# One block's tail reordered on four engines: modulation product, traces, layer norm and the next block's first weights

## The chip, the cores and the metric

The kernel runs on one core of one Trainium2 chip. The metric is the device time of one execution in microseconds. The profiled execution is one of these; its span goes from the first to the last instruction.

## The reference, cut to what matters

The input is x of shape (2, 2048, 512) in f32. Four residual layers follow one another; the kernel has folded the first two into one 512 x 512 matrix and a bias per sequence.

```python
x = x + L0(x)    # one of 64 matrices, chosen per sequence
x = x + L1(x)    # low rank update, chosen per sequence
x = x + L2(x)    # two gated feed-forwards: the sequence's expert and a shared one, blended by two weights
x = x + L3(x)
# L3:
ctx = causal_ema(x, tau_ctx)                                # h = alpha * h + x, along the sequence
wg = sigmoid(x @ Wg[:, :512].T + ctx @ Wg[:, 512:].T + bg)
gated = x * wg
h1 = gelu(x @ Wn1.T + bn1)
mod = 0.5 + sigmoid(h1 @ Wn2.T + bn2)                       # two modulations
traces = causal_ema(gated * mod_d, tau_d)                   # for d = 0, 1
temporal = sum over d of traces_d * blend_d
gate = sigmoid(temporal @ Wtemp.T + btemp)
soma = gelu(x @ Wsoma.T + bsoma)
out = (soma * gate) @ Wout.T
return layernorm(out) * gamma + beta
```

Every matrix product is made of three fp32r products: an operand is split into a high part (a copy into fp32r, on ScalarE) and a low part (value minus high part, on VectorE or POOL). The function `three` issues them.

## The kernel before, in words

**Blocks and halves.** The 4096 tokens are worked in four blocks of 1024, each in two halves (h = 0, 1) of 512 tokens. Channels lie on the partitions, in KT = 4 tiles of 128 (index m or k). Block 0 and block 3 are written out by `body(0, True)` and `body(NBLK - 1, False)`, blocks 1 and 2 run in a loop. `nxt` is true where another block follows: its first steps are then issued inside the tail of this one.

**Feed-forward.** Steps q = 0 to 15 (`quad`) take one weight pair each: raw_a, raw_b (two up matrices, s = 0, 1) and raw_c (down matrix). SyncE loads them (`up_weight`, `down_weight`, `loads`, L293 to L345). POOL combines four quarters of an up matrix into three further operands (`combine`, L441, eight subtractions and sums for both s). ScalarE makes the high part (`up_hi`, `down_hi`), POOL the low part (`up_rest` L453, `down_rest` L462). A pass `up(s, blk, q)` on TensorE (L633) has seven products, in PSUM banks X0 to X3, then X0 to X2 again; before X0 is used again ScalarE copies it out (`copy_first`, L952). VectorE adds them up (`sums`), ScalarE applies gelu, and `down` follows a step later. In `quad(q)` of step 0, ScalarE's order is: copy, down_hi, four gelus, up_hi(0, 1), copy, two high parts, up_hi(1, 1), two high parts; step 1 then begins with its own copy of X0.

**Tail.** The orders are written out by hand, one list per engine, held together by semaphores.
- TensorE (L733 to L834), for each half: soma product (weights slot a), first half of the gate sum (slot b), hidden product n1, second half of the gate sum from the context (slot c, four tiles m, each 12 matmuls), and the modulation product (two banks of three matmuls), which waits for `h1_lo_ready` and `soma_ready`. Then temporal(0), z2_rows(0), out_rows(0), the next block's category(0), temporal(1), category(1), z2_rows(1), out_rows(1). Here temporal is the product with Wtemp, and out_rows the one with Wout. category(0) writes the PSUM banks that the layer norm of half 0 reads; it waits for x_lo of the next block and, tile by tile, for `scaled_ready`. temporal(1) waits for `tp_lo_ready` of all four tiles and for `result_ready` of half 0.
- VectorE: `z2_half` blends the two feed-forwards (L1482) and makes z_lo (L1477); `contexts` scans, `context_rest` makes c_lo; `hidden_rest` (L1506) makes the low part of h1; `gated` (L1511) is the gate sum; a trace is `trace_inputs` (two L1520), `trace_scans` (two L1528) and `trace_sum` (L1534, L1535 for the carry); `temporal_rest` (L1547) gives tp_lo. `soma_gate` (L1554) and `u_rest` (L1558) feed out_rows. `layer_norm` (L1561 to L1580) has five instructions on VectorE and a reciprocal root on POOL (`inverse_std`, L481); its L1572 frees the PSUM row (scaled), its L1579 writes the result. `x_lo` (L1231), `z_rest` and `combos` (L1233) make the next block's operands.
- ScalarE: high parts, gelu and tanh in the order of L1118 to L1165; `modulations(1)` waits for all trace sums of half 0.
- POOL: combine for the next block right after the last step, then the reciprocal roots with up_rest(0) of the next block between the halves.
- SyncE: the tail's weights, the next x, and the eight stores of results (L403 to L408), then the next block's loads.

The first product of the next block waits for rows of the layer norm of half 1: X0, X1, X2, X3 for scaled 1, 2, 3, 4.

Of the kernel before, what the change touches and what calls it, by code (L numbers as in the profile page):

```python
# [65 lines left out]
def build(nc, t, out):  # L66
    ctx = ExitStack()
    with ctx:
# [179 lines left out]
        def _(sp):  # L248
# [84 lines left out]
            def body(blk, nxt):  # L333
# [24 lines left out]
                else:  # L358
                    with sp.Fori(1, QF) as q:
                        loads(q, mine, 0)  # L360
# [41 lines left out]

                for h in range(HV):  # L403
                    for i in range(TT):
                        sp.wait_ge(ids_loaded, IDS)
                        sp.wait_ge(result_ready, blk * (HV * TT) + h * TT + i + 1)
                        sp.dma_start(out[bass.ds(row, 1), bass.ds(j * BLK + (h * TT + i) * P, P), :].rearrange("a p n -> (a p) n"),
                                     wide[:, CTX_IN + i, :]).then_inc(stored[i], ONE_DMA)  # L408
# [11 lines left out]
        def _(pool):  # L420
# [71 lines left out]
            def body(blk, nxt):  # L492

                def quad(q, side):
                    if not (isinstance(q, int) and q == NQ - 1):
                        combine(0, blk, q + 1)
                    down_rest(blk, q, side)
                    if isinstance(q, int) and q == NQ - 1:
                        for order, i in ((1, 0), (2, 2), (3, 1), (4, 3)):
                            low(blk, q, order, i)  # L500
                        return
                    up_rest(0, blk, q + 1)
                    combine(1, blk, q + 1)
                    if isinstance(blk, int) and blk == 0 and 1 <= q <= 2 * PRE:
# [16 lines left out]
                quad(NQ - 1, 1)  # L521
                if nxt:
                    combine(0, blk + 1, 0)
                    combine(1, blk + 1, 0)
# [15 lines left out]
        def _(pe):  # L540
# [147 lines left out]
            def body(blk, nxt):  # L688
# [44 lines left out]
                for h in range(HV):  # L733
# [36 lines left out]
                    for m in range(KT):  # L770
                        for k in range(KT):
                            mm = three(ps[:, WG_BANK + m, :], weight(2, k, m), (c_hi[:, k, :], c_lo[:, k, :]), first=False, last=(k == KT - 1))
                        mm.then_inc(wg_done, 1)

                    pe.wait_ge(h1_lo_ready, blk * HV + (h + 1))
                    pe.wait_ge(soma_ready, per_tile + (h * KT + KT))
                    for d in range(NT):
                        three(ps[:, MOD_BANK + d, :], (n2_hi[:, d, :], n2_lo[:, d, :]), (p_hi[:, 0, :], p_lo[:, 0, :])).then_inc(mod_done, 1)

# [63 lines left out]
        def _(act):  # L843
# [88 lines left out]
            def body(blk, nxt):  # L932
# [136 lines left out]

                def gates(h):  # L1070
                    for m in range(KT):
                        if m == 1:
# [51 lines left out]
                hidden(0)  # L1124
                gates(0)
                modulations(0)
                ctx_parts(1)
                temporal_part(0, 0)
# [5 lines left out]
                hidden(1)  # L1134
                gates(1)
                modulations(1)
                temp_gate(0, 0)
                temporal_part(1, 0)
# [9 lines left out]
                for m in range(1, KT):  # L1148
                    temporal_part(1, m)
                z2_beta(1)  # L1150
                if nxt:
                    act.wait_ge(ln_in_done, blk * (HV * TT) + TT)
                    x_hi(1, blk + 1)
                    z_tiles(0, blk + 1)
                    z_parts(blk + 1)
# [18 lines left out]
        def _(dve):  # L1174
# [58 lines left out]
            def combos(blk, norm=lambda i: None):  # L1233
# [26 lines left out]
                def low(*which):  # L1260
                    for j, k in which:
                        rest(t_sum(j, k), t_parts(j, k))
# [16 lines left out]
                last_sum(1, 7)  # L1279
                low((T4, 0), (T2, 0), (T2, 1), (T3, 0), (T3, 1))  # L1280
                for i in range(2):
                    norm(i)
                low((T4, 1),)
                norm(2)
                z_low(2)
                norm(3)
                z_low(3)

# [45 lines left out]
            def body(blk, nxt):  # L1334
# [172 lines left out]

                def gated(h):
                    for m in range(KT):
                        dve.wait_ge(wg_tanh, per_tile + (h * KT + m + 1))  # L1510
                        dve.scalar_tensor_tensor(wide[:, m, :], act2[:, m % 2, :], 1.0, tile(acc[:, 0], m, h), ALU.add, ALU.mult).then_inc(gated_ready, 1)  # L1511

# [76 lines left out]
                hidden_rest(0)  # L1589
                gated(0)  # L1590
                context_rest(1)
                traces(0, 0)
                for m in range(1, KT):
                    traces(0, m, lambda: temporal_rest(0, m - 1))
                temporal_rest(0, KT - 1)
                hidden_rest(1)
                gated(1)

                traces(1, 0)
                soma_gate(0, 0)  # L1600
                trace_inputs(1, 1)
                for m in range(1, KT):
                    if m == KT - 1:
                        trace_scans(1, 1)
                    soma_gate(0, m)
                    u_rest(0, m - 1)
                u_rest(0, KT - 1)
                temporal_rest(1, 0)
                trace_sum(1, 1)
                traces(1, 2, lambda: temporal_rest(1, 1))  # L1610
                if nxt:
                    x_lo(0, blk + 1)
                    for i in range(TT):
                        layer_norm(0, i)
                traces(1, 3, lambda: temporal_rest(1, 2))
                temporal_rest(1, 3)
                if not nxt:
                    for i in range(TT):
                        layer_norm(0, i)
                if nxt:  # L1620
                    x_lo(1, blk + 1)
                soma_gate(1, 0)
# [63 lines left out]
```

## Time and profile before

| | |
|---|---|
| median of 3 runs | 2597.93 us (2596.91 to 2599.93) |
| profiled execution | 2599.05 us |
| its span | 2597.2 us |
| TensorE busy | 2529.3 us (97%), 11184 matmuls |
| VectorE busy | 1658.9 us (64%) |
| POOL busy | 1547.8 us (60%) |
| ScalarE busy | 967.4 us (37%) |
| mean granted clock | 0.995 |

Busy time is a union of instruction spans. TensorE's matmuls are pipelined, so that a matmul of 128 x 512 shows 0.39 us and the next starts after 0.23; a wait of 0.2 us can hide in the modelled ends. In a timeline, a number in brackets is the engine's idle time before the row, with the instruction that ended it. PE is TensorE, DVE VectorE, ACT ScalarE.

### The profile page before, as it was taken

The page shows a single profiled execution, that of the slowest core. Times are in us where ns is not written, and L with a number is a line of the kernel's source. Part 1 is how long each engine was busy: PE and PEld are TensorE (multiplying, and loading weights), DVE is VectorE, ACT ScalarE, POOL GpSimd, SP SyncE. Part 2 cuts the span into 40 slices and gives each one's busy share as a digit, 9 for nine tenths or more (in the row PEclk, how much of TensorE's full clock was granted, in tenths as well). Part 3 has the DMA queues.
Part 4 walks back from the last instruction along what each step waited for, and adds up shares of the span by engine and source line. Part 5 has one row for each costly group of instructions (what it writes and reads, how often), then busy time and mean ns, then how long its engine had stood idle before and what let it go on. Part 6 is the DMA issues. An engine that isn't in the chain of part 4 may idle for free. (4 is left out here: it accounts for less than half of the span.)

```text
span 2597.2 us, 33898 instructions
## 1 busy us (share of the span) xinstructions
PE 2529.3 (97%) x11184; PEld 2079.6 (80%) x11184; DVE 1658.9 (64%) x2533; ACT 967.4 (37%) x1304; POOL 1547.8 (60%) x1481
## 2 busy tenths in 40 slices
PE   6999999999999999999999999999999999999997
PEld 5888888877778888887778888888777888888886
DVE  7566655668765555567866555656777666555677
ACT  5433333343533333334353333332444333333342
POOL 3988897610297777761049777775006877777300
PEclk9999999999999999999999999999999999999999
DMA  5223322213121112131311111113221111121210
GB/s 178 98 98 113 113 97 69 93 73 134 45 66 49 57 54 68 56 114 57 130 50 57 51 54 57 65 49 114 89 98 57 63 52 48 55 66 60 111 65 33
DMA packets 66651, 198.35 MB, mean 76 GB/s; under 512 B 8118, under 2 KB 8630, under 8 KB 60150
## 3 DMA queue, kind: packets, MB, share of 16 engines
q1 hardware_dynamic: 66550, 197.12, 21.7%
q8 instruction: 50, 0.82, 0.1%
q14 instruction: 51, 0.42, 0.1%
HBM read 174.03 MB, written 23.07 MB: 76 GB/s over the span
## 5 line engine op out<-in xcount | busy, mean ns | idle before, releaser
L472 POOL TENSOR_TENSOR p_lo<-units,p_hi 128x512 fp32r<-128x512 f32 x256 | 381.5, 1510 | 321.4 <-ACT p_hi L987 321.0
L1351 DVE TENSOR_TENSOR act<-ps,act 128x512 f32<-128x512 f32 x576 | 389.8, 686 | 151.0 <-PE ps L545 141.2
L543 PE MATMUL ps<-p_hi,w_lo_c 128*128 128x512 f32 x1024 | 399.7, 390 | 0.0
L987 ACT ACTIVATE p_hi<-units 128x512 fp32r<-128x512 f32 x256 | 160.4, 628 | 642.3 <-DVE units L1357 460.3
L544 PE MATMUL ps<-p_lo,w_hi_c 128*128 128x512 f32 x1024 | 398.5, 389 | 0.0
L545 PE MATMUL ps<-p_hi,w_hi_c 128*128 128x512 f32 x1024 | 398.4, 389 | 0.0
L458 POOL TENSOR_TENSOR w_lo_a<-raw_a,w_hi_a 128x512 fp32r<-128x512 f32 (+1 forms) x256 | 294.8, 1183 | 169.0 <-ACT w_hi_a L884 168.8
L1384 DVE TENSOR_TENSOR acc<-ps,acc 128x512 f32<-128x512 f32 x480 | 311.5, 686 | 41.7 <-PE ps L545 41.1
L543 PE MATMUL ps<-z_hi,w_lo_a 128*128 128x512 f32 x768 | 303.4, 395 | 32.1 <-DVE z_lo L1547 8.7
L484 POOL TENSOR_TENSOR rstd<-mean_var,neg_half 128x1 f32<-128x1 f32 x32 | 17.6, 551 | 504.8 <-DVE mean_var L1571 504.8
L545 PE MATMUL ps<-z_hi,w_hi_a 128*128 128x512 f32 x768 | 300.8, 392 | 0.0
L544 PE MATMUL ps<-z_lo,w_hi_a 128*128 128x512 f32 x768 | 300.8, 392 | 0.0
L458 POOL TENSOR_TENSOR w_lo_b<-raw_b,w_hi_b 128x512 fp32r<-128x512 f32 (+1 forms) x256 | 289.4, 1161 | 17.8 <-ACT w_hi_b L884 17.8
L543 PE MATMUL ps<-z_hi,w_lo_b 128*128 128x512 f32 x640 | 249.4, 390 | 0.0
L545 PE MATMUL ps<-z_hi,w_hi_b 128*128 128x512 f32 x640 | 249.0, 389 | 0.0
L544 PE MATMUL ps<-z_lo,w_hi_b 128*128 128x512 f32 x640 | 249.0, 389 | 0.0
L1357 DVE TENSOR_TENSOR units<-act,units 128x512 f32<-128x512 f32 x256 | 211.8, 827 | 24.4
L545 PEld LDWEIGHTS ps<-p_hi,w_hi_c 128*128 128x128 f32 x1024 | 192.2, 188 | 40.1
L543 PEld LDWEIGHTS ps<-p_hi,w_lo_c 128*128 128x128 f32 x1024 | 192.2, 188 | 39.7
L544 PEld LDWEIGHTS ps<-p_lo,w_hi_c 128*128 128x128 f32 x1024 | 192.2, 188 | 39.6
L1351 DVE TENSOR_TENSOR units<-ps,act 128x512 f32<-128x512 f32 x192 | 132.0, 690 | 140.0 <-PE ps L545 100.8
L543 PEld LDWEIGHTS ps<-z_hi,w_lo_a 128*128 128x128 f32 x768 | 145.5, 189 | 71.9 <-issue 10.8
(241 smaller groups left out, 4922.7 us busy)
## 6 DMA issues: line engine op xcount, KB each, us to landing
raw_a<-Wi_in SPq DMA_DIRECT2D x64, 512.0 KB, 3.3
raw_b<-Wi_in SPq DMA_DIRECT2D x64, 512.0 KB, 3.3
raw_c<-Wo_in SPq DMA_DIRECT2D x64, 512.0 KB, 3.6
wide<-g_in SPq DMA_DIRECT2D x8, 1024.0 KB, 5.7
w_hi_a<-pre_hi SPq DMA_DIRECT2D x8, 1024.0 KB, 4.8
w_lo_a<-pre_lo SPq DMA_DIRECT2D x8, 1024.0 KB, 7.0
w_hi_b<-pre_hi SPq DMA_DIRECT2D x8, 1024.0 KB, 4.8
w_lo_b<-pre_lo SPq DMA_DIRECT2D x8, 1024.0 KB, 7.0
```

The costliest lines, as they stand in the source:

```text
L458: ins = pool.tensor_tensor(flat(w_lo[s])[:, cols], raw[s][:, at, :].rearrange("p s n -> p (s n)"), flat(w_hi[s])[:, cols].bitcast(F32), AL ...
L472: pool.tensor_tensor(p_lo[:, i, :], units[:, i, :], p_hi[:, i, :].bitcast(F32), ALU.subtract).then_inc(p_lo_ready, 1)
L484: pool.tensor_tensor(rstd[:, i % 2, :], mean_var[:, i % 2, 1:2], neg_half[:, :], ALU.pow).then_inc(rstd_ready, 1)
L543: pe.matmul(dst, w[1], v[0], start=first, stop=False)
L544: pe.matmul(dst, w[0], v[1], start=False, stop=False)
L545: return pe.matmul(dst, w[0], v[0], start=False, stop=last)
L987: act.activation(p_hi[:, tile_at, :], units[:, tile_at, :], ACT.Copy).then_inc(p_hi_ready, 1)
L1351: dve.tensor_tensor(dst, ps[:, bank, :], other, ALU.add).then_inc(sum_ready, 1)
L1357: dve.tensor_tensor(units[:, i, :], value, units[:, i, :], ALU.mult).then_inc(p_ready, 1)
L1384: dve.tensor_tensor(dst, ps[:, O_BANK + m, :], src, ALU.add).then_inc(acc_done, 1)
```

## The change

- POOL: before the combine for the next block it waits until z2_half(0) has made its four low parts. In step 0 of each block `down_rest` comes after `up_rest(0, blk, 1)`, where it came before.
- SyncE: the first up matrix of step 1 of the next block is loaded between the stores of the two halves. The other two loads of step 1 are taken out of the loop.
- TensorE: the modulation product comes behind tile 0 of the context product, where it came behind tile 3. ScalarE has the modulations between gate tile 0 and gate tiles 1 to 3.
- VectorE: gate sums are spread between the parts of the first two traces of each half, and the sums with the second half of the context follow them. In half 1 all traces come before x_lo(0) and the layer norms of half 0; temporal_rest(1, 3) stands between layer norms 0 and 1, and x_lo(1) behind layer norm 3.
- ScalarE: x_hi(1) of the next block comes before z2_beta(1).
- VectorE in `combos`: all low parts come before the four layer norms of half 1, where the norms stood between them.

```diff
@@ -356,7 +356,11 @@
                 else:
-                    with sp.Fori(1, QF) as q:
+                    sp.wait_ge(up_split, passes + 2)
+                    up_weight(1, mine, 1)
+                    sp.wait_ge(down_split, blk * NQ + 1)
+                    down_weight(mine, 1)
+                    with sp.Fori(2, QF) as q:
                         loads(q, mine, 0)
...
@@ -401,6 +405,9 @@
                 for h in range(HV):
+                    if nxt and h:
+                        sp.wait_ge(up_split, passes + PASSES + 1)
+                        up_weight(0, bass.ds(expert1, 1), 1)
                     for i in range(TT):
...
@@ -494,12 +501,15 @@
                         combine(0, blk, q + 1)
-                    down_rest(blk, q, side)
+                    if not (isinstance(q, int) and q == 0):
+                        down_rest(blk, q, side)
                     if isinstance(q, int) and q == NQ - 1:
...
                     up_rest(0, blk, q + 1)
+                    if isinstance(q, int) and q == 0:
+                        down_rest(blk, q, side)
                     combine(1, blk, q + 1)
...
@@ -520,6 +530,7 @@
                 if nxt:
+                    pool.wait_ge(z2_lo_ready, blk * (HV * KT) + KT)
                     combine(0, blk + 1, 0)
...
@@ -771,11 +782,11 @@
                         mm.then_inc(wg_done, 1)
-
-                    pe.wait_ge(h1_lo_ready, blk * HV + (h + 1))
-                    pe.wait_ge(soma_ready, per_tile + (h * KT + KT))
-                    for d in range(NT):
-                        three(ps[:, MOD_BANK + d, :], (n2_hi[:, d, :], n2_lo[:, d, :]), (p_hi[:, 0, :], p_lo[:, 0, :])).then_inc(mod_done, 1)
+                        if m == 0:
+                            pe.wait_ge(h1_lo_ready, blk * HV + (h + 1))
+                            pe.wait_ge(soma_ready, per_tile + (h * KT + KT))
+                            for d in range(NT):
+                                three(ps[:, MOD_BANK + d, :], (n2_hi[:, d, :], n2_lo[:, d, :]), (p_hi[:, 0, :], p_lo[:, 0, :])).then_inc(mod_done, 1)
 
...
@@ -1067,8 +1078,8 @@
 
-                def gates(h):
-                    for m in range(KT):
+                def gates(h, tiles):
+                    for m in tiles:
                         if m == 1:
...
@@ -1122,8 +1133,9 @@
                 hidden(0)
-                gates(0)
+                gates(0, (0,))
                 modulations(0)
+                gates(0, (1, 2, 3))
                 ctx_parts(1)
...
@@ -1132,8 +1144,9 @@
                 hidden(1)
-                gates(1)
+                gates(1, (0,))
                 modulations(1)
+                gates(1, (1, 2, 3))
                 temp_gate(0, 0)
...
@@ -1147,10 +1160,11 @@
                     temporal_part(1, m)
-                z2_beta(1)
                 if nxt:
...
                     x_hi(1, blk + 1)
+                z2_beta(1)
+                if nxt:
                     z_tiles(0, blk + 1)
...
@@ -1277,14 +1291,11 @@
                 last_sum(1, 7)
-                low((T4, 0), (T2, 0), (T2, 1), (T3, 0), (T3, 1))
-                for i in range(2):
+                low((T4, 0), (T2, 0), (T2, 1), (T3, 0), (T3, 1), (T4, 1))
+                for m in (2, 3):
+                    z_low(m)
+                for i in range(TT):
                     norm(i)
-                low((T4, 1),)
-                norm(2)
-                z_low(2)
-                norm(3)
-                z_low(3)
 
...
@@ -1505,10 +1516,9 @@
 
-                def gated(h):
-                    for m in range(KT):
-                        dve.wait_ge(wg_tanh, per_tile + (h * KT + m + 1))
-                        dve.scalar_tensor_tensor(wide[:, m, :], act2[:, m % 2, :], 1.0, tile(acc[:, 0], m, h), ALU.add, ALU.mult).then_inc(gated_ready, 1)
+                def gated(h, m):
+                    dve.wait_ge(wg_tanh, per_tile + (h * KT + m + 1))
+                    dve.scalar_tensor_tensor(wide[:, m, :], act2[:, m % 2, :], 1.0, tile(acc[:, 0], m, h), ALU.add, ALU.mult).then_inc(gated_ready, 1)
 
...
@@ -1587,38 +1597,58 @@
                 hidden_rest(0)
-                gated(0)
+                gated(0, 0)
+                trace_inputs(0, 0)
+                gated(0, 1)
+                trace_scans(0, 0)
+                gated(0, 2)
+                trace_sum(0, 0)
+                gated(0, 3)
+                trace_inputs(0, 1)
+                trace_scans(0, 1)
                 context_rest(1)
-                traces(0, 0)
-                for m in range(1, KT):
-                    traces(0, m, lambda: temporal_rest(0, m - 1))
-                temporal_rest(0, KT - 1)
+                trace_sum(0, 1)
+                traces(0, 2, lambda: temporal_rest(0, 0))
+                traces(0, 3, lambda: temporal_rest(0, 1))
+                temporal_rest(0, 2)
+                temporal_rest(0, 3)
                 hidden_rest(1)
-                gated(1)
-
-                traces(1, 0)
+
+                gated(1, 0)
+                trace_inputs(1, 0)
+                gated(1, 1)
+                trace_scans(1, 0)
+                gated(1, 2)
+                trace_sum(1, 0)
+                gated(1, 3)
+                trace_inputs(1, 1)
+                trace_scans(1, 1)
                 soma_gate(0, 0)
-                trace_inputs(1, 1)
-                for m in range(1, KT):
-                    if m == KT - 1:
-                        trace_scans(1, 1)
-                    soma_gate(0, m)
-                    u_rest(0, m - 1)
-                u_rest(0, KT - 1)
+                trace_sum(1, 1)
+                soma_gate(0, 1)
+                u_rest(0, 0)
+                trace_inputs(1, 2)
+                soma_gate(0, 2)
+                u_rest(0, 1)
                 temporal_rest(1, 0)
-                trace_sum(1, 1)
-                traces(1, 2, lambda: temporal_rest(1, 1))
+                soma_gate(0, 3)
+                u_rest(0, 2)
+                u_rest(0, 3)
+                trace_scans(1, 2)
+                temporal_rest(1, 1)
+                trace_sum(1, 2)
+                traces(1, 3, lambda: temporal_rest(1, 2))
                 if nxt:
                     x_lo(0, blk + 1)
+                    layer_norm(0, 0)
+                    temporal_rest(1, 3)
+                    for i in range(1, TT):
+                        layer_norm(0, i)
+                    x_lo(1, blk + 1)
+                else:
+                    temporal_rest(1, 3)
                     for i in range(TT):
                         layer_norm(0, i)
-                traces(1, 3, lambda: temporal_rest(1, 2))
-                temporal_rest(1, 3)
-                if not nxt:
-                    for i in range(TT):
-                        layer_norm(0, i)
-                if nxt:
-                    x_lo(1, blk + 1)
                 soma_gate(1, 0)
...
```

## Rows read from the trace of the kernel before

**Rows 1.** TensorE's waits: engine, what waited, releaser: us in total, times, longest us
```profile
PE ps L543 <- DVE z_lo L1477: 5.5, 4, 1.8
...
PE ps L543 <- ACT units L952: 4.0, 4, 1.6
```

**Rows 2.** Timeline at the tail's start, blocks 1 and 3 (columns: start us, us, instruction, idle)
```profile
1180.99 2.45 DVE L1482 SCALAR_TENSOR_TENSOR acc<-acc,w_col 128x512 f32<-128x512 f32 x2 [0.79 <-ACT acc L1035]
...
2458.10 1.42 DVE L1482 SCALAR_TENSOR_TENSOR acc<-acc,w_col 128x512 f32<-128x512 f32 x2 [0.85 <-ACT acc L1035]
...
2460.39 0.47 PE L543 MATMUL ps<-z_hi,w_lo_a 128*128 128x512 f32 x1 [0.40 <-DVE z_lo L1477]
```

**Rows 3.** Timeline of block 1 from the last temporal tanh to the gate product of half 1
```profile
1269.72 0.69 ACT L1111 ACTIVATE act<-ps,half_bias 128x512 f32<-128x512 f32 x1 [1.51 <-PE ps L545]
...
1273.60 0.47 PE L543 MATMUL ps<-w_hi_b,c_lo 128*128 128x512 f32 x1 [2.23 <-issue]
...
1274.90 1.41 DVE L1520 SCALAR_TENSOR_TENSOR units<-units,blend,wide 128x512 f32<-128x512 f32 x2
...
1279.86 2.28 DVE L1231 TENSOR_TENSOR z_lo<-wide,z_hi 128x2048 fp32r<-128x2048 f32 x1
...
1283.14 0.74 DVE L1572 SCALAR_TENSOR_TENSOR act<-ps,mean_var,gamma 128x512 f32<-128x512 f32 x1
...
1284.60 0.39 PE L543 MATMUL ps<-z_hi,w_lo_c 128*128 128x512 f32 x1
...
1299.23 0.80 PE L543 MATMUL ps<-z_hi,w_lo_a 128*128 128x512 f32 x1 [3.58 <-DVE z_lo L1547]
```

**Rows 4.** Stretches: from:to, us, busy us (instructions) by engine, granted clock, DMA share, GB/s
```profile
1299.00:1302.60 3.60, 3.37 (x8) 2.73 (x9) 0.17 (x1) 3.60 (x5) 0.00 (x0) 0.53 0.01 2
1913.30:1916.90 3.60, 3.54 (x9) 2.79 (x10) 3.48 (x6) 1.67 (x2) 0.00 (x0) 0.53 0.68 263
...
546.31:673.08 126.77, 121.25 (x533) 99.67 (x534) 95.09 (x136) 55.67 (x83) 2.21 (x4) 0.99 0.25 95
1184.63:1311.74 127.11, 121.22 (x532) 99.70 (x533) 95.17 (x136) 55.70 (x84) 2.21 (x4) 0.99 0.25 95
1824.38:1950.00 125.62, 121.32 (x532) 99.67 (x533) 94.31 (x135) 55.58 (x84) 2.20 (x4) 0.99 0.25 96
2460.39:2578.64 118.25, 110.54 (x485) 90.47 (x485) 90.64 (x135) 49.57 (x80) 2.20 (x4) 0.99 0.16 63
```

**Rows 5.** Timeline of block 1 around the two modulation products
```profile
1210.83 0.69 DVE L1506 TENSOR_TENSOR p_lo<-act,p_hi 128x512 fp32r<-128x512 f32 x1 [1.55 <-ACT p_hi L1068]
...
1212.16 0.69 ACT L1077 ACTIVATE act<-ps,half_bias 128x512 f32<-128x512 f32 x1 [1.37 <-PE ps L545]
...
1223.08 0.50 PE L543 MATMUL ps<-z_hi,w_lo_a 128*128 128x512 f32 x1
...
1224.33 2.50 DVE L1502 TENSOR_TENSOR c_lo<-wide,c_hi 128x512 fp32r<-128x512 f32 x4 [2.54 <-ACT c_hi L1053]
...
1247.29 2.55 ACT L1101 ACTIVATE acc<-acc,cols 128x512 f32<-128x512 f32 x4
...
1251.11 0.69 DVE L1506 TENSOR_TENSOR p_lo<-act,p_hi 128x512 fp32r<-128x512 f32 x1 [3.00 <-ACT p_hi L1068]
```

**Rows 6.** POOL's waits for the first load of a block's second weight pair
```profile
POOL raw_a L446 <- DMA raw_a<-Wi_in: 4.8, 3, 2.6
```

**Rows 7.** Timeline of the first pass, in block 0 and at the start of block 2
```profile
71.78 2.54 POOL L466 TENSOR_TENSOR w_lo_c<-raw_c,w_hi_c 128x512 fp32r<-128x512 f32 x2
...
87.91 0.50 PE L543 MATMUL ps<-z_hi,w_lo_a 128*128 128x512 f32 x1 [0.36 <-ACT units L952]
...
1348.63 0.74 POOL L446 TENSOR_TENSOR raw_a<-raw_a 128x256 f32<-128x256 f32 x1 [2.58 <-DMA raw_a<-Wi_in]
...
1349.37 0.63 ACT L975 ACTIVATE units<-units 128x512 f32<-128x512 f32 x1
...
1362.73 1.75 POOL L472 TENSOR_TENSOR p_lo<-units,p_hi 128x512 fp32r<-128x512 f32 x1
```

## The prediction

> **What bounds the kernel now.** I read the page first: TensorE is busy for 97% of the span, so the change can only win back TensorE's waits. The view of TensorE's waits names them, and the timelines of the engines around each say what ends it. The long feed-forward part has none worth naming; they lie in the first pass of a block and in its tail (blend, traces, layer norm). Three kinds matter. (1) At the start of the tail TensorE waits for the first z_lo: 5.5 us in four blocks [rows 1], of which the last block, with no next block to prepare, has only 0.40 [rows 2]. (2) The output product of half 0 waits 2.23 us for the last u_rest, and the gate product of half 1 waits 3.58 us for temporal_rest(1, 3) [rows 3]. At the second wait the clock falls to its lower level: a mean of 0.53 granted over 3.6 us. In block 2 it fell at the first of the two instead, around 1913.3 [rows 4]. (3) In the second weight pair of a block, TensorE waits for ScalarE's copy of product X0: 4.0 us in four blocks [rows 1].
>
> The profiled execution took 2599.05 us with a span of 2597.2; the median of the runs is 1.1 us below it. The sum is made on rows of the span and taken off the median.
>
> **The change, part by part.**
>
> *Combine behind z2_lo (POOL).* Before, the eight subtractions for the next block run beside z2_half(0), and two of VectorE's L1482 take 2.45 us; in the last block, without them, 1.42 [rows 2]. With the new wait all blocks look like the last one: 5.5 - 4 x 0.4 = **3.9 us won**. Behind the new wait POOL holds only the combine and the reciprocal roots, and nobody needs either for 90 us. The combine collides with z2_half(1) instead. VectorE's slack there is the 1.55 us that it sits idle before hidden_rest(0) [rows 5], and 0.44 us more by which p_lo is early (below). By the rows the subtractions cost VectorE about 1 us (2.45 less 1.42), so this stays hidden.
> The Trainium skill (SBUF — State Buffer, "Who interferes with whom") states that a VectorE instruction with two SBUF inputs and a GpSimd instruction that reads SBUF exclude each other for a whole instruction. The trace agrees in kind (2.45 against 1.42); by full exclusion the sum would be smaller by the 3 us of the third rival.
>
> *Modulation product behind tile 0.* A tile of the context product is 12 matmuls, and 48 take 11.0 us at the full clock (1273.60 to 1284.60) [rows 3]: 0.227 us each and 2.72 a tile, after what the first one loses; six modulation matmuls are 1.36. The work is the same; the question is whether h1_lo is there. Tile 0 of half 0 is done by 1211.96 (its tanh starts at 1212.16), p_lo at 1210.83 + 0.69 = 1211.52 [rows 5]: 0.44 us early. For half 1 tile 0 is due 162 matmuls later, near 1249.1, and p_lo now ends at 1251.80 [rows 5]. It must come 2.7 us earlier. It does if VectorE ends half 0's traces in time. The last gate tanh moves to 1212.16 + 3 x 2.72 + 1.36 = 1221.7, so its gate sum ends at 1223.1. Then come inputs and scans of trace 1 (3.75), four context rests (2.5) [rows 5], a sum with its carry (0.9) and two whole traces. A trace is 4.96 us from inputs to carry (1274.90 to 1279.86) [rows 3], plus 0.2 of latency. The last sum ends at 1240.5. ScalarE's copy (0.63) and z2_beta (2.55) [rows 5] are then done by 1243.7, and hidden(1) starts when TensorE delivers, near 1246.5. So p_lo of half 1 is again 0.44 us early, with 2.8 us of slack. The early tanh also removes a pause in soma(1): matmul 1223.08 ran 0.50 us [rows 5], like a first one after a pause, where one that runs on takes 0.39 (1284.60) [rows 3]. Pause and slow start I put at 0.3 us a block, an estimate.
>
> *Traces of half 1 ahead, gate sums between them.* The last temporal tanh, 1269.72 + 0.69 [rows 3], is TensorE's pace. Behind it stand soma_gate, u_part and u_rest, 0.7 us each: 1272.5. The output product starts then instead of at 1273.60, **1.1 us won**, and ends near 1283.4. After u_rest VectorE has left: trace 2 from its scans on (4.96 - 1.41 + 0.3) and trace 3 (4.96), 8.8 us. So x_lo(0) starts at 1281.3 instead of 1279.86, and scaled(0) ends 4.02 us after that start, as now (1283.14 + 0.74) [rows 3], at 1285.3. The category product, which started at 1284.60 without a wait, **now waits** 1.9 us, until 1285.3. Its tile 1 waits 0.5 us more, since temporal_rest(1, 3) (0.6) stands between layer norms 0 and 1. It ends at 1296.7. All that temporal(1) needs is there by then: it starts at 1296.7 instead of 1299.23, **2.5 us won** (the 1.1 is in it), and at the full clock. Its 48 matmuls took 12.51 us (1299.23 to the 1311.74 that closes the window) against 11.0: **1.5 us won**. Block 1: 2.5 + 1.5 + 0.3 = 4.3. Block 0 is 0.34 us shorter now and block 2 1.49 [rows 4], and all would come down to one length: 4.0 and 2.8. The last block waits for result(0, 0), behind both traces before and after the change. There VectorE has a rest, a sum with carry and the inputs of trace 2 less to do after u_rest (0.6 + 0.9 + 1.3 = 2.8), and u_rest ends 1.1 earlier: 3.9 + 1.5 + 0.3 = 5.7 of its 118.25 us [rows 4]. Sum **16.8 us**.
>
> *Copies of next x and z.* ScalarE's x_hi(1) moves ahead of z2_beta(1), both into idle time; z2_beta is needed only by the rows turned 20 us later. On VectorE z_low(3) now precedes layer norm 3: a rest more (2.5 / 4 = 0.6 us) ahead of product X3 and of POOL's inverse_std, whose chain is priced next.
>
> *First pass: raw_a loaded early, down_rest behind up_rest(0).* POOL waited 4.8 us for raw_a in three exits, at most 2.6 and so about 1.1 in the two others [rows 6]; the early load removes that. SyncE's new wait is for up_rest(0) of the next block, which POOL makes before the reciprocal roots of half 1, so half 1's stores behind it are not held; raw_c of step 1 is loaded later, behind down_rest, but ScalarE takes it only after the X0 copy. But down_rest (2.54) filled the time in which ScalarE ran its gelus and w_hi_a [rows 7]. Now it stands between up_rest(0) and combine(1), and combine(1) ends the chain to up_hi(1) and the copy that TensorE waits for. Start of block 0: no load is saved, the chain is 2.5 us longer, and **2.5 us are lost** behind the matmul at 87.91 [rows 7]. Exit of block 1: inverse_std comes 0.6 later, up_rest(1) follows, and combine(0) ends at 1349.6. ScalarE is free at 1350.0 (1349.37 + 0.63) and ends w_hi_a at 1351.7. Then up_rest(0) 4.9, down_rest 2.5, combine(1) 3.85: 1363.0 against 1362.73 [rows 7], 0.25 lost. In the two other exits, where only 1.1 us of load is saved, 0.75 each: **1.75 lost**. Bounds: were the chain not to bind, the 4.0 us of that wait could go; at the other end 2.5 is lost in all four, 10. I keep the worked value.
>
> *Clock.* These first-pass waits become 2.6 to 3.0 us in one piece. Of the waits above, 3.58 lowered the clock and 2.23 did not, but one of that size in block 2 did [rows 3, 4]. I charge two of four, 2 x 1.5 = **3.0 lost**; the bounds are none and four. The 1.9 us waits of the category product I charge nothing.
>
> Sum: 3.9 + 16.8 - 2.5 - 1.75 - 3.0 = 13.45; 2597.93 - 13.45 = **2584.5 us**.
>
> **Rivals.**
> 1. *The clock falls at every new wait*, in first pass and category product, eight times: 16.45 - 8 x 1.5 = 4.45 won, 2593.5. For it: block 2. Against: the 2.23 us.
> 2. *The first pass costs nothing*: w_lo_a comes 2 us earlier and no chain binds. The 2.5, 1.75 and 3.0 go: 2577.2.
> 3. *Combine collides in full*: four subtractions of 0.74 us [rows 7] delay VectorE 3.0 us where it has 2.0 of slack; 1.0 x 3 blocks: 2587.5.
> 4. *The new wait takes the place of the old*: the last u_rest or the scans run 3 us later than drawn up, and scaled(0) with them, in four blocks (12): 2596.5, no change. Decides: x_lo(0) later than 1284.
> 5. *Slower*: the modulation product of half 1 stands before an h1_lo no earlier than now. TensorE waits 2.7 us, and 1.5 for the clock, in four blocks (17), the 16.8 is gone, the first pass still costs 7.25, combine gives 3.9: 2618. Decides: half 0's last trace sum after 1243.3; I have 1240.5.
> That the edits do nothing is left out: the order of each engine is written out by hand.
>
> **How the numbers follow.** Forecast 0.60, rivals 1 to 5: 0.10, 0.09, 0.09, 0.08, 0.04. The likeliest case alone spans 2580 to 2589. The range 2575 to 2594 takes in rivals 1 to 3 and leaves out 4 and 5. About 0.2% (5.2 us) is what a measurement can tell from no change: faster is below 2592.7. The forecast, rivals 2 and 3 and a third of rival 1 give 0.81; slower is rival 5, 0.04; no change is the rest, 0.15.
>
> **What would show it.** Right: a soma wait of 0.4 us in all blocks; modulation matmuls without a wait; a category wait near 1.9 us; none before temporal(1); the wait for the X0 copy grown to 2.6 to 3.0 us, also in block 0. Wrong: p_lo of L1506 ending a TensorE wait, or x_lo(0) over 9.5 us behind the last u_rest.

## The result, and the profile after

The changed kernel takes 2591.32 us (median of 8 runs, 2589.78 to 2592.36) against 2598.22 for the kernel before on the same chip (8 runs): a ratio of 0.9971, 95% interval 0.9962 to 0.998. It is 6.9 us faster, where 13.45 were forecast. The profiled execution took 2592.36 us, the longest of the eight, with a span of 2590.5; its lines stand a few numbers lower down: L1482, L1572 and L1579 are now L1493, L1582 and L1589, ScalarE's L952 is L963, GpSimd's (POOL in the rows) L446 and L466 are L453 and L473.

The view of TensorE's waits, for [rows 1]:
```profile
PE ps L554 <- ACT units L963: 11.7, 4, 3.0
...
PE ps L554 <- DVE act L1582: 10.7, 11, 1.6
PE ps L554 <- issue: 5.3, 4, 1.3
...
PE ps L554 <- DVE z_lo L1488: 1.3, 4, 0.4
```
The wait for the first z_lo fell from 5.5 to 1.3 us. The output product ("issue") waits 1.32 us in each block instead of 2.23 to 2.30. But the wait for the copy of product X0 grew from 4.0 to 11.7 us, in four waits of 2.85 to 2.98.

The windows of the four tails, with the same ends as in [rows 4] (from the soma product to the second category product, in the last block to the second rows):
```profile
548.71:671.43 122.72, 119.69 (x532) 98.50 (x533) 96.53 (x136) 57.72 (x85) 9.15 (x12) 1.00 0.26 99
1185.28:1308.13 122.85, 119.65 (x532) 98.53 (x533) 96.63 (x136) 57.81 (x85) 9.15 (x12) 1.00 0.26 99
1821.78:1944.65 122.87, 119.69 (x532) 98.52 (x533) 96.62 (x136) 57.80 (x85) 9.15 (x12) 1.00 0.26 99
2458.70:2571.17 112.47, 108.62 (x484) 89.41 (x485) 90.32 (x135) 49.94 (x80) 2.20 (x4) 1.00 0.17 66
```
Against 126.77, 127.11, 125.62 and 118.25 us these are 4.05, 4.26, 2.75 and 5.78 shorter, 16.84 together, at a granted clock of 1.00 throughout. GpSimd's busy time in the first three grew from 2.2 to 9.15 us: that is the combine, which now lies there.

The timeline of block 1, for [rows 2], [rows 5] and [rows 3] (p_lo, the modulation product, x_lo(0) and scaled(0), the category and the temporal product):
```profile
1183.08 1.41 DVE L1493 SCALAR_TENSOR_TENSOR acc<-acc,w_col 128x512 f32<-128x512 f32 x2 [0.79 <-ACT acc L1046]
...
1211.67 0.68 DVE L1517 TENSOR_TENSOR p_lo<-act,p_hi 128x512 fp32r<-128x512 f32 x1
...
1212.62 0.40 PE L554 MATMUL ps<-p_hi,n_lo 128*128 128x512 f32 x1
...
1281.60 2.28 DVE L1245 TENSOR_TENSOR z_lo<-wide,z_hi 128x2048 fp32r<-128x2048 f32 x1
...
1284.89 0.74 DVE L1582 SCALAR_TENSOR_TENSOR act<-ps,mean_var,gamma 128x512 f32<-128x512 f32 x1
...
1285.77 0.47 PE L554 MATMUL ps<-z_hi,w_lo_c 128*128 128x512 f32 x1 [1.65 <-DVE act L1582]
...
1297.25 0.39 PE L554 MATMUL ps<-z_hi,w_lo_a 128*128 128x512 f32 x1
```
The two blends of L1493 take 1.41 us, where the last block took 1.42 before. The modulation product starts without a wait, 0.27 us behind the end of p_lo. The category product waits 1.65 us for scaled(0). The temporal product, which waited 3.58 us, runs on.

Now the side that lost. The timeline of the first pass in block 0, for the first half of [rows 7]:
```profile
75.24 4.95 POOL L465 TENSOR_TENSOR w_lo_a<-raw_a,w_hi_a 128x512 fp32r<-128x512 f32 x4 [3.71 <-ACT w_hi_a L895]
80.14 3.00 POOL L473 TENSOR_TENSOR w_lo_c<-raw_c,w_hi_c 128x512 fp32r<-128x512 f32 x2
83.10 1.19 POOL L453 TENSOR_TENSOR raw_b<-raw_b 128x256 f32<-128x256 f32 x1
...
87.04 1.70 ACT L895 ACTIVATE w_hi_b<-raw_b 128x1792 fp32r<-128x1792 f32 x1 [2.69 <-POOL raw_b L458]
...
90.31 0.80 PE L554 MATMUL ps<-z_hi,w_lo_a 128*128 128x512 f32 x1 [2.98 <-ACT units L963]
```
GpSimd idles 3.71 us before up_rest(0), and down_rest (L473), which filled that time before, stands in the chain behind it: down_rest, combine(1), w_hi_b, copy, matmul. The matmul that started at 87.91 starts at 90.31.

The windows from the product behind that wait (A12) to the first down product, in block 0 and in the exits of blocks 0, 1 and 2:
```profile
90.31:96.03 5.72, 5.72 (x18) 4.62 (x19) 1.37 (x2) 0.90 (x1) 5.72 (x6) 0.72 0.21 63
725.62:732.74 7.12, 7.12 (x19) 5.60 (x19) 2.36 (x4) 1.14 (x2) 7.12 (x8) 0.56 0.20 74
1363.54:1369.25 5.71, 5.71 (x18) 4.57 (x19) 1.38 (x2) 0.90 (x1) 5.71 (x6) 0.72 0.17 52
1999.00:2006.02 7.02, 7.02 (x18) 5.60 (x19) 2.41 (x4) 1.21 (x2) 7.02 (x8) 0.57 0.20 75
```
The same 18 matmuls took 4.22 or 4.23 us in each of these four places before, at a clock of 1.00; the first of them:
```profile
87.91:92.13 4.22, 4.22 (x18) 3.49 (x19) 1.37 (x2) 0.90 (x1) 4.22 (x5) 1.00 0.00 0
```
Behind each of the four waits the clock fell to its lower level, at two of them for so long that nearly the whole stretch ran on it. The excess is 1.5 + 2.9 + 1.5 + 2.8 = 8.7 us.

So the sum by the traces: 16.84 (tails) + 4.2 (soma waits: those for the first z_lo) - 2.4 (start of block 0) - 2.87 (three exits, from the second category product to the A12 product: 0.94, 1.07 and 0.86 longer) - 8.7 (clock) = 7.1, against 6.7 between the spans. The 2.4 flatters the start of block 0: the wait itself grew by 2.62 us (0.36 to 2.98), and the set-up ahead of it ended 0.28 us earlier in this execution (the product behind its wait of 5.28 us starts at 61.34 instead of 61.62).

### The profile page after: what moved, and what is told of

It reads as the page before. It is cut to its first block and busy times, and to the rows that moved or that the text cites. A ratio compares the mean times of both kernels' runs of the same rounds, so it can differ in the third digit from the quotient of the medians.

```text
span 2590.5 us, 33890 instructions
## 1 busy us (share of the span) xinstructions
PE 2530.7 (98%) x11184; PEld 2081.2 (80%) x11184; DVE 1655.8 (64%) x2533; ACT 971.6 (38%) x1304; POOL 1545.1 (60%) x1481
## 5 line engine op out<-in xcount | busy, mean ns | idle before, releaser
L554 PE MATMUL ps<-z_hi,w_lo_a 128*128 128x512 f32 x768 | 302.9, 394 | 19.2 <-ACT units L963 11.7
```

What stands on the lines that cost most here:

```text
L554: pe.matmul(dst, w[1], v[0], start=first, stop=False)
```

## The experiments

Ten kernels, each timed beside the kernel before on the same chip. That kernel took 2598.22 us beside the changed kernel, e1, e4, e5 and e6, 2599.00 beside e2, e3, e7 and e8, and 2598.51 beside e10 and e11, so a difference between experiments of different groups is uncertain by some 0.8 us. Theory: the tail gains what the trace shows; GpSimd's chain in the first pass loses it again, and more than half of that loss is the clock. Rivals: the order on GpSimd is neutral; the slow stretches have another cause than the clock.

**e1: down_rest first again.**
```diff
-                    if not (isinstance(q, int) and q == 0):
-                        down_rest(blk, q, side)
+                    down_rest(blk, q, side)
...
                     up_rest(0, blk, q + 1)
-                    if isinstance(q, int) and q == 0:
-                        down_rest(blk, q, side)
                     combine(1, blk, q + 1)
```


> The changed kernel with down_rest(0) ahead of up_rest(0) again, as before the change, on GpSimd; the early loads stay. Theory (GpSimd's chain sets the first pass, and each wait of 2.85 to 2.98 us there costs the lower clock as well): the start of block 0 wins back 2.4 us of wait and 1.5 of clock; in the three exits down_rest fills GpSimd's idle 1.8 us, the wait for the X0 copy shrinks from 2.85-2.95 to about 1.1 us, and the clock drops of 2.9, 1.5 and 2.8 us are gone: 2591.3 - 3.9 - 5.4 - 7.2 = 2574.8 us. Rival (the order on GpSimd is neutral, and ScalarE or the load sets this wait): within 1 us of 2591.3. Rival (the wait shrinks but the clock falls all the same): 2591.3 - 2.4 - 5.4 = 2583.5.

Measured 2574.63 us (2574.23 to 2575.88), a ratio of 0.991 (0.9896 to 0.9925). The theory's number stands; both rivals fall. The timeline of the exit of block 0 in e1:
```profile
704.02 0.74 POOL L458 TENSOR_TENSOR raw_a<-raw_a 128x256 f32<-128x256 f32 x1
704.71 2.55 POOL L473 TENSOR_TENSOR w_lo_c<-raw_c,w_hi_c 128x512 fp32r<-128x512 f32 x2
707.22 4.92 POOL L465 TENSOR_TENSOR w_lo_a<-raw_a,w_hi_a 128x512 fp32r<-128x512 f32 x4
...
719.26 0.50 PE L551 MATMUL ps<-z_hi,w_lo_a 128*128 128x512 f32 x1 [1.03 <-ACT units L960]
```
down_rest covers the time in which ScalarE makes w_hi_a, and GpSimd has no gap. The waits for the X0 copy are 0.43, 1.03, 0.16 and 1.61 us, and the four stretches behind them take 4.21 or 4.22 us each at a clock of 1.00.

**e5: TensorE kept busy during the wait.** Twelve matmuls whose result is overwritten stand between the products X3 and A12 of the second weight pair.
```diff
+                if fill:
+                    fill(s)
                 pe.wait_ge(first_copied, n + 1)
                 product(X0, s, A12, lambda k: zed(2 + k, 0))
...
+                def fill(s):
+                    results(0)
+                    for _ in range(2):
+                        for k in range(2):
+                            three(ps[:, O_BANK, :], (operands(w_hi[s], S1, k), operands(w_lo[s], S1, k)), t_parts(T1, k), first=(k == 0), last=(k == 1))
...
```


> The changed kernel with 12 matmuls (2.7 us) on a free bank put into the stretch where TensorE waits for the copy of X0, in the second weight pair of each block; their result is overwritten. The wait ends when it did. Theory (the 8.7 us behind these waits are the clock, which falls because TensorE stands still): with TensorE busy the clock stays, the stretch from the A12 product to the first down product is 4.2 us in all four, and the time falls by 8.7 us to 2582.6. Rival (those stretches are slow for another reason, such as late operands or SBUF traffic of GpSimd): no gain, 2591 or a little more.

Measured 2584.72 us (2583.73 to 2585.92), ratio 0.9947 (0.9935 to 0.996): 6.6 us faster than the changed kernel, though 48 matmuls more are done. The windows of e5 with the same ends, in block 0 and the first exit:
```profile
91.74:95.99 4.25, 4.25 (x18) 3.48 (x19) 1.36 (x2) 0.89 (x1) 4.25 (x5) 1.00 0.00 0
725.59:729.80 4.21, 4.21 (x19) 3.48 (x19) 1.39 (x2) 0.89 (x1) 4.21 (x5) 1.00 0.00 0
```
From the end of the first of these stretches to A12 in the first exit it takes 629.60 us, and 629.59 in the changed kernel, so the wait is where it was, and the clock alone is back: the slow stretches were the clock, and the clock fell because TensorE stood still. Of the 8.7 us expected 2.1 are missing. The spans differ by 7.5 us, and e5's profile had lost 1.0 in the set-up, which runs ahead of all edits (the product behind the wait of 5.28 us starts at 62.35 instead of 61.34); the rest lies between profile and median.

**e4: the first pass alone, on the kernel before.** SyncE's early loads and GpSimd's order (the diff's first, second and third part), nothing else.

> The kernel before with the early loads and down_rest(0) behind up_rest(0) alone; all else as before the change. Theory (the first pass loses by itself what the comparison of the two traces says): 2.4 us of wait at the start of block 0, 2.9 in the three exits, and 8.7 for the lower clock at all four waits, 14.0 us slower than before: about 2612. By the prediction's own steps (2.5 + 1.75 + 3.0): 2605.5. Rival (the first pass costs nothing, as in the prediction's second rival): 2598.

Measured 2606.03 us (2602.95 to 2612.92), ratio 1.0037 (1.0024 to 1.005): 7.8 us slower than before. The rival falls. In the profiled execution so does the theory's number: the waits are those of the changed kernel (2.94, 2.89, 2.87 and 2.94 us), but the clock fell at two of them only. Windows of e4 behind the four waits:
```profile
90.05:95.76 5.71, 5.71 (x18) 4.58 (x19) 1.36 (x2) 0.89 (x1) 5.71 (x6) 0.72 0.21 67
...
729.56:733.82 4.26, 4.26 (x19) 3.49 (x19) 1.38 (x2) 0.90 (x1) 4.26 (x5) 1.00 0.00 0
1368.57:1374.40 5.83, 5.83 (x18) 4.62 (x19) 1.38 (x2) 0.90 (x1) 5.83 (x6) 0.71 0.22 67
2009.86:2014.07 4.21, 4.21 (x18) 3.49 (x19) 1.36 (x2) 0.90 (x1) 4.21 (x5) 1.00 0.00 0
```
The prediction's charge, two of four, is what happened in this execution; in the changed kernel's it was four of four. Other executions of e4 were longer: three of the seven took 2611.6 to 2612.9 us, which is the theory's 2612. Their mean granted clock was 0.991 to 0.992, against 0.994 in the three that took 2603.0 to 2603.7.

**e6: the tail alone, on the kernel before.** The edits of TensorE's, ScalarE's and VectorE's order in the tail; loads, GpSimd and the order of the T4 and z remainders as before.

> The kernel before with the edits of the tail alone: modulation product behind tile 0, traces of half 1 ahead, gate sums between them, copies of next x ahead. Early loads, GpSimd's order, the wait for z2_lo and the order of the T4 and z copies are as before the change. Theory (the stage gains are its own): 16.8 us faster than before, 2581.4, with category product waits of about 1.6 us, soma waits still 1.7 us in blocks 0 to 2, and no wait over 2 us in the first pass. Rival (the stage gains hang on the other edits, or are given back in the first pass because the block before ends earlier while the loads and GpSimd's chain do not): between 2586 and 2598.

Measured 2581.95 us (2580.79 to 2583.07), ratio 0.9935 (0.9922 to 0.9948): 16.3 us faster than before, 9.4 faster than the whole change. Its waits:
```profile
PE ps L543 <- DVE act L1574: 10.0, 8, 1.8
PE ps L543 <- DVE z_lo L1480: 5.5, 4, 1.8
...
PE ps L543 <- ACT units L952: 4.1, 4, 1.6
```
None is over 2 us, and the clock falls nowhere behind the set-up.

**e3 and e11: the combine early again**, in the changed kernel and in e7 (below). Both drop the one line `pool.wait_ge(z2_lo_ready, ...)`.

> The changed kernel without GpSimd's wait for z2_lo ahead of the next block's combine: it runs again beside the first z2 half. Theory: the soma waits of blocks 0 to 2 go back from 0.24-0.40 to 1.65-1.77 us, 4.2 us slower, 2595.5. Rival (VectorE is slowed by something else at that place, or the combine costs as much beside the second half): within 1 us of 2591.3.

> The kernel e7 without GpSimd's wait for z2_lo ahead of the next block's combine. No wait of this kernel is over 2 us, so the price of that wait can be read without the clock. Theory: soma waits back at 1.65 to 1.8 us in blocks 0 to 2, 4.2 us slower: 2574.8. Rival (it is worth the 3.1 us by which the changed kernel lost without it, and that was not the clock's doing): 2573.7.

e3 measured 2594.44 us (2593.21 to 2596.3), 3.1 slower than the changed kernel; e11 2574.68 us (2573.96 to 2575.13), 4.1 slower than e7. In both the soma waits are back at 5.5 us or a little more; in e11:
```profile
PE ps L550 <- DVE z_lo L1488: 5.5, 4, 1.8
```
The clean price is that of e11. In e3's profile the clock fell behind three of the four first-pass waits, not four, and gave a part back.

**e2 and e10: no early loads**, in the changed kernel and in e7.
```diff
-                    sp.wait_ge(up_split, passes + 2)
-                    up_weight(1, mine, 1)
-                    sp.wait_ge(down_split, blk * NQ + 1)
-                    down_weight(mine, 1)
-                    with sp.Fori(2, QF) as q:
+                    with sp.Fori(1, QF) as q:
...
-                    if nxt and h:
-                        sp.wait_ge(up_split, passes + PASSES + 1)
-                        up_weight(0, bass.ds(expert1, 1), 1)
```


> The changed kernel without SyncE's early loads of raw_a, raw_b and raw_c for the second step of a block; GpSimd's order stays as changed. Theory (GpSimd's chain from raw_a on sets the wait for the X0 copy in the three exits, so the 4.8 us that it waited for raw_a before come back in full): 2591.3 + 4.8 = 2596 us, with waits of 4 to 5.5 us in the exits and 2.98 unchanged at the start of block 0. Rival (the early load hides nothing that matters, since ScalarE's w_hi_a ends later than the load): 2591.3, waits unchanged.

> The kernel e7 without SyncE's early loads of raw_a, raw_b and raw_c. Theory (with down_rest first nothing else fills the time of the load, so the waits of the stage-only kernel come back in the exits: 0.7 to 0.9 us before the third weight pair's first product in two of them, and 1.05 to 1.6 us for the X0 copy in all three, 5.3 us against 3.0 now; no wait is over 2 us, so the clock stays): 2570.6 + 2.4 = 2573.0. Rival (the load costs what it cost with the changed order, where its loss moved the time by 0.9): 2571.5. Rival (hidden): 2570.6.

e2 measured 2592.26 us (2591.39 to 2596.25), 0.9 slower; e10 2574.43 us (2573.16 to 2575.35), 3.9 slower than e7. Neither theory's number came; e2 came within 1 us of its rival's, but not for the rival's reason (waits unchanged, the load hides nothing). In e2 the wait of GpSimd for raw_a is back:
```profile
707.23 0.74 POOL L446 TENSOR_TENSOR raw_a<-raw_a 128x256 f32<-128x256 f32 x1 [1.38 <-DMA raw_a<-Wi_in]
```
It moves the whole exit of block 0 by 1.4 us (second rows of the tail to A12), but TensorE's wait for the copy stays at 2.88, since the products ahead of it come later too, 0.75 us of it in one new wait; and the clock fell behind three waits instead of four. The three exits of e2 are together 5.0 us longer than in the changed kernel, and the slow stretches cost 4.7 us instead of 8.7: the clock gave back most of the loss. Without clock falls, in e10, the three exits are together 4.2 us longer than in e7 by the traces: the early load is worth some 1.4 us an exit. I had added up only the waits that I could name (2.4 us).

**e7: trace 3 behind the layer norms**, on e1.
```diff
                 trace_sum(1, 2)
-                traces(1, 3, lambda: temporal_rest(1, 2))
                 if nxt:
                     x_lo(0, blk + 1)
                     layer_norm(0, 0)
-                    temporal_rest(1, 3)
+                    temporal_rest(1, 2)
                     for i in range(1, TT):
                         layer_norm(0, i)
+                    traces(1, 3)
+                    temporal_rest(1, 3)
                     x_lo(1, blk + 1)
...
```
ScalarE copies trace 3 behind three of the next z tiles; the last block keeps its order.

> The kernel e1 (changed kernel, down_rest first) with the last trace of half 1 put behind the four layer norms of half 0 in blocks 0 to 2, and ScalarE's copy of that trace behind three of the next z tiles. Theory (the category product waits 1.6 us because trace 3 stands ahead of x_lo and of the first layer norm; only temporal(1), 11 us later, needs trace 3): the category wait of 1.61 us goes, temporal(1) waits at most 0.3 us, and three blocks win 1.3 to 1.6 each: 2574.6 - 4.2 = 2570.4. Rival (VectorE is the bound of this stretch, so that the wait only moves to temporal(1)): 2574.6, with a wait of over 1 us there.

Measured 2570.57 us (2569.78 to 2571.08), ratio 0.9891 (0.9876 to 0.9907): the fastest kernel of the study, 28.4 us under the kernel before beside it (2599.00) and, across two groups, 20.8 under the changed one. The waits of e7:
```profile
PE ps L551 <- DVE act L1583: 5.4, 6, 0.9
PE ps L551 <- ACT units L960: 3.3, 4, 1.6
PE ps L551 <- DVE z_lo L1558: 1.7, 3, 0.6
```
The category product waits no more; the temporal product waits 0.49 to 0.61 us for trace 3 in three blocks.

**e8: layer norms ahead of three remainders**, on e1.
```diff
-                low((T4, 0), (T2, 0), (T2, 1), (T3, 0), (T3, 1), (T4, 1))
-                for m in (2, 3):
-                    z_low(m)
+                low((T4, 0), (T2, 0), (T2, 1), (T3, 0), (T3, 1))
                 for i in range(TT):
                     norm(i)
+                low((T4, 1),)
+                for m in (2, 3):
+                    z_low(m)
```


> The kernel e1 with the four layer norms of half 1 ahead of the remainders of T4(1) and of the two z tiles, which only the fifth to seventh product of the pass read. Theory (products X2 and X3 wait 0.92 and 0.85 us for layer norms 2 and 3, which stand behind 1.9 us of remainders): both waits go, some 1.7 us in each of three exits: 2574.6 - 5.1 = 2569.5. Rival (the wait moves to the products that read those remainders, or the first pass is set by GpSimd anyway): 2574.6, with new waits before A22 or S4, or a longer one for the X0 copy.

Measured 2578.35 us (2578.13 to 2580.21), ratio 0.9923 (0.991 to 0.9937): 3.7 slower than e1. Theory and rival both missed the mechanism. The timeline of e8 at the exit of block 0:
```profile
697.07 3.44 DVE L1269 TENSOR_TENSOR z_lo<-acc,z_hi 128x512 fp32r<-128x512 f32 x2
...
695.31 5.79 POOL L465 TENSOR_TENSOR w_lo_b<-raw_b,w_hi_b 128x512 fp32r<-128x512 f32 x4
...
701.16 0.74 PE L551 MATMUL ps<-t_hi,w_lo_a 128*128 128x512 f32 x1 [2.58 <-DVE act L1360]
```
and the row of the z remainders in e1:
```profile
686.65 1.28 DVE L1269 TENSOR_TENSOR z_lo<-acc,z_hi 128x512 fp32r<-128x512 f32 x2
```
The two z remainders, 1.28 us in e1, take 3.44 here: they run beside up_rest(1), which GpSimd starts as soon as the last layer norm has its root, and which itself takes 5.79 us instead of 4.50. The sums behind them are late, TensorE waits 2.58 to 2.81 us in a new place, and the clock falls behind two of these three waits. The change had put these remainders ahead of the norms, and so out of GpSimd's way.

## Why the prediction was right and where it was wrong

*Combine behind z2_lo.* Right: 3.9 forecast, 4.2 by the soma waits, 4.1 by e11. The collision with z2_half(1), the third rival, cost TensorE nothing: p_lo was early enough, by 0.27 us. The Trainium skill (SBUF — State Buffer, "Who interferes with whom") states that a VectorE instruction with two SBUF inputs contends with a GpSimd instruction that reads SBUF. These runs agree in kind: 1.41 us against 2.45 for the same two instructions here, 1.28 against 3.44 in e8.

*Modulation product and traces.* Right: 4.0, 4.3, 2.8 and 5.7 us forecast, 4.05, 4.26, 2.75 and 5.78 measured; e6 has 16.3 for the tail by itself, against 16.8. x_lo(0) of block 1 started 96.3 us behind the first soma product of its tail (1185.28 to 1281.60), where 96.7 was worked out (1184.63 to 1281.3), and the category wait was 1.62 to 1.65 us where 1.9 was put. Of the clock it was right that the four falls of the tail go and that 1.65 us costs none. The fourth and the fifth rival did not happen.

*First pass.* The place and the chain were right, at the start of block 0 with its size too: 2.5 forecast, 2.6 by the wait itself. The three exits were mis-sized: 1.75 forecast, 2.87 measured. Of the 1.12 missing, 0.82 lie in the exit of block 1 (0.25 forecast, 1.07 measured):
```profile
1346.78 1.69 ACT L895 ACTIVATE w_hi_a<-raw_a 128x1792 fp32r<-128x1792 f32 x1
...
1353.44 2.99 POOL L473 TENSOR_TENSOR w_lo_c<-raw_c,w_hi_c 128x512 fp32r<-128x512 f32 x2
1356.40 1.19 POOL L453 TENSOR_TENSOR raw_b<-raw_b 128x256 f32<-128x256 f32 x1
```
w_hi_a ended 40.34 us behind the second category product (1308.13 to 1348.47), and 39.96 was drawn up (1311.74 to 1351.7). The chain was drawn up with 2.5 us for down_rest; behind up_rest(0) the next step starts 2.95 to 2.96 us after it in all exits. VectorE's sums run beside it there, and in e1's exit of block 0, where it takes 2.55, they don't; that they are the reason was not tested by itself. These two steps, 0.38 and 0.46 us, make up the 0.82. In the two other exits down_rest took as much too long, and yet they came out only 0.19 and 0.11 us above the 0.75 that was put for each without a chain of its own: why is not shown, and so near a hit is luck. The second rival falls with e4.

*Clock.* This is the term that failed: "I charge two of four, 2 x 1.5 = **3.0 lost**", against 8.7 us in the profile, and 6.6 won back by e5 between the medians. Both are above its upper bound, four falls or 6.0 us. Two things were wrong in it. All four waits lowered the clock, not two; and a fall was priced at the 1.5 us of the rows before, while two of the four here cost 2.8 and 2.9. The count went by 2.23 and 3.58 us; the same trace has two more long waits, in blocks 0 and 3:
```profile
660.47 0.55 PE L543 MATMUL ps<-z_hi,w_lo_a 128*128 128x512 f32 x1 [3.15 <-DVE z_lo L1547]
...
2564.96 0.47 PE L543 MATMUL ps<-z_hi,w_lo_a 128*128 128x512 f32 x1 [4.40 <-DVE wide L1579]
```
The clock fell behind both (0.53 granted over the 3.6 us from 660.80 and from 2565.40). So it fell behind each of the three waits over 3 us, and behind one of the four of 2.23 to 2.30. The first rival had the right mechanism for the first pass, and the wrong one for the category product, where 1.6 us lowered nothing. The 5.7 us by which the clock was undercharged and the 1.1 of the exits make up the 6.8 us between 2584.5 and 2591.32; each of the other terms is off by 0.4 at most. That the time still lies within the range is not to this term's credit: the range had room for the first rival's eight falls of 1.5 us, and four dearer ones fit into it.

Of the edits one lost: e1 undoes only the place of down_rest and wins 16.7 us. ScalarE's order of x_hi(1) and z2_beta(1) has no run of its own, and e8 tests the order in `combos` in part only.

## What to carry to other kernels

A step that is moved out of one gap lands in a chain: before moving it, find which engine idles for what in the old place (here GpSimd for ScalarE's w_hi_a), since the step may have been free there. Price a new TensorE wait that is as long as those that lowered the clock in the kernel's own profile with its clock as well, each of them and at the dearest fall seen (here that would have given 6.0 us, nearer to 8.7 than 3.0 but still too little); where such a wait can be shortened or filled with work, do that first. Order VectorE's two-input work by what GpSimd does at that time, not only by who needs it first.

## What the runs showed of the hardware

- Behind the set-up, the profiles of before, after, e2, e3, e4 and e8 hold 32 waits of TensorE between 2.2 and 4.5 us; the clock fell behind 22 of them. Behind the waits of up to 1.99 us there it never fell, in any of the twelve profiles. The set-up is left out of this count; in e4's it fell 1.5 us behind the end of a wait of 2.00. With the same 2.9 us in the same place of the program it fell in one kernel and not in the other (725.62 in the changed kernel, 729.56 in e4). What decides is open: no run here changed it by itself.
- Falls have different lengths: 18 matmuls took 5.7 us behind two waits and 7.0 to 7.1 behind two others, in one execution. Why is open too.
- A fall ahead of a wait for VectorE costs less than it takes: in block 2 of the kernel before it came at the output product, and the wait before the temporal product, 3.58 us in block 1, was 1.99 there.
- e4's times spread over 2603 to 2613 us, where those of kernels without a wait over 2 us (e1, e6, e7, e10, e11) stay within 2.3. The longer an execution of e4, the lower its mean granted clock: 0.994 near 2603, 0.993 at 2606, 0.991 to 0.992 near 2612. That fits a clock that falls at a changing number of such waits from one execution to the next; the falls themselves were seen in one execution only.
